# VectorE prepares three weight units and adds six early steps around the finish of group 13; gate products wait copy by copy

### What is the reference?

```python
# attention: 32 query heads of 16, 8 key heads, 512 positions, 2 sequences
scores = einsum('bqhd,bkhd->bhqk', q, k) / sqrt(16)
out = einsum('bhqk,bkhd->bqhd', softmax(scores), v).reshape(B, S, E)
...
def nf4_quant_dequant(w):                      # blocks of 64
    flat = w.reshape(-1, 64)
    absmax = max(abs(flat), axis=1, keepdims=True)
    normalized = flat / where(absmax == 0, 1.0, absmax)
    idx = searchsorted((NF4_CODE[:-1] + NF4_CODE[1:]) * 0.5, normalized)
    return (NF4_CODE[idx] * absmax).reshape(shape)
# feed-forward: w1, w2 are 1376 x 512, w3 is 512 x 1376
h = silu(x @ dq1.T) * (x @ dq2.T)
y = h @ dq3.T
```

### Which lines change?

The six last early steps (39 to 44, of the third early unit) are no longer added by GpSimd: ScalarE makes only their signs, without the scaled copy, the later of them into the idle buffer `XNT`, and VectorE adds them one after the other ahead of `finish(14)`. The statistics of x's first half and the preparation of units 1 to 3 stand ahead of `finish(13)` instead of behind it, and the multiplications `scaled(1)` to `scaled(3)`, which stood behind attention, follow each preparation. A gate product for w1 waits for the copy of w1's tile alone, the one for w2 for the second copy. The moved body of `scaled` is unchanged and left out below.

```diff
@@ -45,6 +45,7 @@
 EARLY = [(W12, 0), (W3, 0), (W3, 1)]
 LATE = [(W12, h) for h in range(1, NH)] + [(W3, k) for k in range(2, len(PAIRS))]
 EARLY_STEPS = EDGES_N * len(EARLY)
+POOL_STEPS = EARLY_STEPS - 6
 LATE_STEPS = EDGES_N * len(LATE)
 LEAD = 8
 
@@ -338,8 +339,8 @@
             sem(n) for n in ("max_ps", "max_read", "ms_ready", "mt_tr", "mt_ev", "ld_rows"))
         st_ps, exp_done, pv_done, os_ev, et_tr, et_used, x_attn = (
             sem(n) for n in ("st_ps", "exp_done", "pv_done", "os_ev", "et_tr", "et_used", "x_attn"))
-        am_done, w3_v, e_term, e_add, w3_dq, w3_tr, w3_ev, mark_done = (
-            sem(n) for n in ("am_done", "w3_v", "e_term", "e_add", "w3_dq", "w3_tr", "w3_ev", "mark_done"))
+        am_done, w3_v, e_term, e_add, w3_dq, w3_tr, w3_ev, mark_done, e_mark = (
+            sem(n) for n in ("am_done", "w3_v", "e_term", "e_add", "w3_dq", "w3_tr", "w3_ev", "mark_done", "e_mark"))
         edge_done = [sem("edge_done_a"), sem("edge_done_b")]
         nf_v, dq_done, dq_tr, dq_ev, gu_ps, silu_done, ht_done, y_ps, x_ffn = (
             sem(n) for n in ("nf_v", "dq_done", "dq_tr", "dq_ev", "gu_ps", "silu_done", "ht_done", "y_ps", "x_ffn"))
@@ -400,6 +401,12 @@
                 return buf[0:ht_rows(k)].rearrange("p (w e) -> p w e", w=2)
             n = sum(ht_rows(p) for p in PAIRS[k])
             return buf[:, 0:4 * n].rearrange("p (g h) -> p g h", g=4)
+
+        def early_mark(s):
+
+            if s < POOL_STEPS + 2:
+                return like(EMARK[:, s % 2], EARLY[s // EDGES_N])
+            return like(XNT[:, s - POOL_STEPS - 2, :], EARLY[s // EDGES_N])
 
         def half_of(a, w):
 
@@ -614,6 +621,26 @@
                 own.wait()
                 V.reciprocal(am[:, 3, :], am[:, 2, :]).then_inc(am_done, 1)
 
+            def scaled(h):
+
+                n = ht_rows(h)
+                b3 = WR[0:n, h % RING].rearrange("p w (b k) -> p (w b) k", k=BLK)
+                dve.wait_ge(am_done, h + 1)
+                V.tensor_tensor(b3, b3, AM[0:n, h % RING, 3].unsqueeze(2).broadcast_to([n, 2 * E // BLK, BLK]), ALU.mult)\
+                 .then_inc(nf_v, 1)
+
+            def early_edge(s):
+
+                u, i = divmod(s, EDGES_N)
+                acc = like(EACC[u % 2], EARLY[u])
+                dve.wait_ge(e_mark, s - POOL_STEPS + 1)
+                if s == POOL_STEPS:
+                    dve.wait_ge(e_add, adds_after(s - 1))
+                else:
+                    own.wait()
+                dst = codes(EARLY[u]) if i == EDGES_N - 1 else acc
+                own.step(V.scalar_tensor_tensor(dst, early_mark(s), float(STEPS[i]) / 2, acc, ALU.mult, ALU.add))
+
             def first_tile():
 
                 dve.wait_ge(am_done, 1)
@@ -672,25 +699,20 @@
                             row_max(n + 2, t, j)
                         if j == 0 and t and 0 <= n + 3 < NG:
                             evac_stack(n + 3, t - 1)
+                        if j == 0 and t == 0 and n == NG - 1:
+                            statistics(1, 0)
+                            for h in range(1, RING):
+                                prepare(h)
+                                scaled(h)
+                        if j == 0 and t == 0 and n == NG:
+                            for s in range(POOL_STEPS, EARLY_STEPS):
+                                early_edge(s)
                         if j == 0 and t == 0 and 0 <= n - 2:
                             finish(n - 2)
-                    if n == NG - 1:
-                        if t == 0:
-                            statistics(1, 0)
-                        else:
-                            prepare(t)
 
 
             dve.wait_ge(et_tr, NG)
             dve.wait_ge(pv_done, NG * TS_)
-
-            def scaled(h):
-
-                n = ht_rows(h)
-                b3 = WR[0:n, h % RING].rearrange("p w (b k) -> p (w b) k", k=BLK)
-                dve.wait_ge(am_done, h + 1)
-                V.tensor_tensor(b3, b3, AM[0:n, h % RING, 3].unsqueeze(2).broadcast_to([n, 2 * E // BLK, BLK]), ALU.mult)\
-                 .then_inc(nf_v, 1)
 
             def edge(t):
 
@@ -758,12 +780,12 @@
                     dve.wait_ge(x_ffn, n - NT + 1)
                 V.tensor_tensor(X[:, i, :], X[:, i, :], bank(6 + n % 2), ALU.add).then_inc(x_ffn, 1)
 
-            scaled(1)
             statistics(1, 1)
             dve.wait_ge(e_add, EDGES_N - 1)
             scale_codes(0, codes((W12, 0)))
             normalise(1)
-            dve.wait_ge(e_add, (EDGES_N - 1) * len(EARLY))
+            dve.wait_ge(e_add, (EDGES_N - 1) * 2)
+            own.wait()
             for p in range(4):
                 w3_finish_early(p)
             def finish_unit(unit):
@@ -781,7 +803,7 @@
                 for unit in LATE:
                     if t == LAST[unit] + 1:
                         finish_unit(unit)
-                for h in range(2, NH):
+                for h in range(4, NH):
                     if t == max(0, FIRST[W12, h] - 8):
                         scaled(h)
                     if h >= 4 and t == FIRST[W12, h] - 12:
@@ -987,7 +1009,7 @@
 
             def sums(lo, hi):
 
-                for s in range(lo, hi):
+                for s in range(lo, min(hi, POOL_STEPS)):
                     u, i = divmod(s, EDGES_N)
                     if i:
                         k = adds_after(s)
@@ -1139,11 +1161,15 @@
                     act.wait_ge(nf_v, 2)
                 if i == 0 and unit[0] == W3:
                     act.wait_ge(w3_v, 2)
-                if s >= 2:
+                if 2 <= s < POOL_STEPS + 2:
                     act.wait_ge(e_term, s - 1)
                 src = codes(unit)
-                made[s] = own.step(A.activation(like(EMARK[:, s % 2], unit), src, ACT.Sign, scale=float(SIGNS[i][0]),
-                                                bias=const("edge_bias", src.shape[0])[:, i:i + 1]))
+                ins = A.activation(early_mark(s), src, ACT.Sign, scale=float(SIGNS[i][0]),
+                                   bias=const("edge_bias", src.shape[0])[:, i:i + 1])
+                if s < POOL_STEPS:
+                    made[s] = own.step(ins)
+                else:
+                    ins.then_inc(e_mark, 1)
 
             def signs(lo, hi):
 
@@ -1153,6 +1179,8 @@
                         sign(0)
                     if s + 1 < EARLY_STEPS:
                         sign(s + 1)
+                    if s >= POOL_STEPS:
+                        continue
                     own.wait(made[s])
                     if i == 0:
                         dst = EACC[u % 2]
@@ -1526,13 +1554,14 @@
             def gate_up(h):
 
                 n = ht_rows(h)
-                pe.wait_ge(dq_ev, 2 * (h + 1))
                 if h == 0:
                     pe.wait_ge(ln_ev, 2 * NT)
                 for b in range(NB):
                     if h:
                         pe.wait_ge(ht_done, 2 * (h - 1) + b + 1)
                     for w in range(2):
+                        if b == 0:
+                            pe.wait_ge(dq_ev, 2 * h + w + 1)
                         for c in range(EC):
                             mm = T.matmul(bank(2 + 2 * w + b)[0:n], DQT[:, h % 2, w, c, 0:n], XNT[:, c, b * S:b * S + S],
                                           start=(c == 0), stop=(c == EC - 1))
```

### What did one profiled run look like?

How to read it: one execution, slowest core, us unless ns; L and a number is a source line. 1 busy time by engine, 2 the same in 40 slices (tenths; PEclk the granted TensorE clock), 3 DMA queues, 4 the chain that set the end, 5 groups by cost and what they waited for, 6 DMA issues and landing times. The chain is left out here.

```text
span 1330.1 us, 12092 instructions
## 1 busy us (share of the span) xinstructions
PE 1146.8 (86%) x3696; PEld 486.6 (37%) x3696; DVE 1114.5 (84%) x1284; ACT 795.4 (60%) x987; POOL 582.0 (44%) x454
## 2 busy tenths in 40 slices
PE   6868888887658788898789988889988999998998
PEld 3433333332224344343334333333433333343443
DVE  7877888887699999999856789999999999997311
ACT  1047888888698888898501367655665565642100
POOL 0275566664200000000000068998898999883000
PEclk9958999999888889998989979999999999999999
DMA  7000000000001000011000420100071012001000
GB/s 276 1 1 1 2 2 2 1 2 2 17 0 32 17 31 13 0 35 44 1 18 0 155 100 16 42 9 8 32 245 40 8 36 83 8 32 45 8 24 32
DMA packets 30991, 47.24 MB, mean 36 GB/s; under 512 B 8368, under 2 KB 16816, under 8 KB 30672
## 3 DMA queue, kind: packets, MB, share of 16 engines
q1 hardware_dynamic: 30928, 46.47, 10.2%
HBM read 44.10 MB, written 2.23 MB: 35 GB/s over the span
## 5 line engine op out<-in xcount | busy, mean ns | idle before, releaser
L1089 POOL TENSOR_TENSOR arena<-arena 128x1024 f32<-128x1024 f32 x128 | 300.1, 2358 | 45.5 <-DVE arena L866 44.9
L866 DVE TENSOR_TENSOR_SCAN arena<-psum,arena 128x1024 f32<-128x1024 f32 x128 | 290.1, 2277 | 1.5 <-POOL arena L1076 1.5
L1627 PE MATMUL psum<-arena 128*128 128x512 f32 x512 | 253.2, 609 | 15.8 <-POOL arena L1089 15.3
L1311 ACT ACTIVATE psum<-arena 128x512 f32<-128x512 f32 (+1 forms) x256 | 166.3, 682 | 154.3 <-DVE arena L866 153.4
L1177 ACT ACTIVATE arena<-arena 128x1024 f32<-128x1024 f32 (+2 forms) x210 | 223.8, 1106 | 51.6 <-DVE arena L710 38.0
L710 DVE SCALAR_TENSOR_TENSOR arena<-arena 128x1024 f32<-128x1024 f32 (+2 forms) x182 | 207.0, 1188 | 0.0
L641 DVE TENSOR_REDUCE arena<-psum 128x1 f32<-128x512 f32 x256 | 169.8, 685 | 41.2 <-PE psum L1423 38.8
L1537 PE MATMUL psum<-arena 128*128 128x512 f32 (+1 forms) x352 | 164.1, 627 | 17.4 <-ACT arena L1212 17.3
L982 POOL TENSOR_TENSOR arena<-arena 128x4 f32<-128x4 f32 x8 | 8.7, 1085 | 381.0 <-DVE arena L534 381.0
L1627 PEld LDWEIGHTS psum<-arena 128*128 128x128 f32 x512 | 95.6, 194 | 157.4 <-issue 107.6
L1128 ACT ACTIVATE arena<-psum 128x1024 f32<-128x1024 f32 x128 | 125.9, 1020 | 38.8 <-PE psum L1441 38.6
(11 more groups left out here) (154 smaller groups left out, 1485.6 us busy)
## 6 DMA issues: line engine op xcount, KB each, us to landing
arena<-rows SPq DMA_DIRECT2D x32, 512.0 KB, 7.5
arena<-w SPq DMA_DIRECT2D x20, 256.0 KB, 3.0
arena<-w_in SPq DMA_DIRECT2D x16, 256.0 KB, 2.7
arena<-w_out SPq DMA_DIRECT2D x4, 1024.0 KB, 5.5
arena<-w SPq DMA_DIRECT2D x1, 2752.0 KB, 17.4
arena<-x SPq DMA_DIRECT2D x2, 1024.0 KB, 8.4
arena<-arena SPq DMA_DIRECT2D x128, 1.0 KB, 1.7
arena<-w_in SPq DMA_DIRECT2D x1, 2048.0 KB, 8.0
```

What stands on the lines that cost most here:

```text
L866: V.tensor_tensor_scan(HF_[:, q % HN, :], bank(2 + 2 * (q % 2), 2), db.rearrange("p n t -> p (n t)"), 0.0, ALU.mult, ALU.add).then_inc(sca ...
L1089: G_.tensor_tensor(G[q % GN], HF_[:, q % HN, :], CR[:, 2 * p:2 * p + 2, :].rearrange("p n t -> p (n t)"), ALU.mult)\
L1311: A.activation(psum[:, at_ + h:at_ + S], D[k % 2][:, h:S], ACT.Exp, scale=AC[:, NS * (k % DC) + n:NS * (k % DC) + n + 1]).then_inc(da_done, 1)
L1627: mm = T.matmul(bank(YS), ident, G[q % GN][:, h * S:h * S + S], start=False, stop=(p == PER - 1 and h == 1))
```

### How fast was the old version?

| | before |
|---|---|
| time, median of 3 runs | 1333.72 us (1332.59 to 1334.98) |
| profiled execution: its time / its span | 1331.91 / 1330.1 us |
| DVE busy | 1114.5 us (84%) |
| PE busy | 1146.8 us (86%) |
| ACT busy | 795.4 us (60%) |
| POOL busy | 582.0 us (44%) |
| L710, adds of the late steps (DVE) | 207.0 us in 182, 1188 ns each |
| L999, adds of the early steps (POOL) | 98.8 us in 42, 2353 ns each |
| L1177, signs of the late steps (ACT) | 223.8 us in 210, 1106 ns each |
| L1537, gate products (PE) | 164.1 us in 352, 627 ns each |

### What did the forecast say?

It took ScalarE as nearly saturated at attention's end and VectorE as the bound of the weight stage behind it: 3 us plus 3.5 us plus 0, together 6.5 off 1333.7, gave 1327.2 us, between 1323.5 and 1331.5.

### Faster or slower?

The edit saved 0.89% of the run time.

| | before | after |
|---|---|---|
| time, median | 1333.35 us (1332.59 to 1334.98, 4 runs) | 1319.56 us (1319.1 to 1320.28, 4 runs) |
| profiled execution: its time / its span | 1331.91 / 1330.1 us | 1320.02 / 1318.1 us |

The kernel is 13.8 us faster at the median; the ratio is 0.9911 with a 95% interval of 0.9888 to 0.9935. I forecast 1327.2 us, from 1323.5 to 1331.5: the direction held, the size did not.

The account below looks back on a forecast made before the run.

Parts of the forecast that it names:

- The fill of VectorE's 11.7 us gap and the early finishes: End of the attention loop: preparations and multiplications fill VectorE's idle time before group 13's finish; group 15's finish starts 3 us sooner.
- six adds in the place of the preparations of weight units: VectorE between finishes 13 and 14: six adds, 7.0 us, replace 8.2 us, so finish 14 can start about 1.2 us earlier.
- fewer copies on ScalarE: ScalarE at attention's end: six scaled copies of about 1 us go, so its last exponentials end some 3 us sooner.
- Three multiplications off VectorE's list: Weight stage behind attention: VectorE no longer does three multiplications there, 3.5 us more gained.
- The finer wait of the gate products: Gate products in the weight stage: TensorE is released earlier but does not bind there, so 0 gained.
- VectorE alone bounds that stage: Weight stage behind attention: VectorE sets the pace, busy 262.10 of 266 us, so its 3.5 us saving counts in full.

### Why the size was wrong

**The main cause of the 13.8 us:** about 7 to 8 us are work taken off the lists of VectorE and ScalarE, where the prediction had 6.5; about 5 us more come from TensorE's clock at the end of the weight stage, for which the prediction had no term. In the profiled pair the work from VectorE's statistics behind the weight stage to the next layer's first convolution took 18.99 us before, with TensorE granted 0.50 of full speed for some 14 us, and 13.94 us after, at 1.00.

**The fill of VectorE's 11.7 us gap and the early finishes: right, and worth more than forecast.** The forecast was that the finish of group 15 comes 3 us sooner, by six adds in the place of the preparations of weight units and by fewer copies on ScalarE (a finish is the last division and add of an attention group, 15 the last group). It came 3.3 us sooner in an execution that had started 0.6 us late, so 3.9 us. With the early adds put back on GpSimd the kernel was 4.2 to 4.3 us slower, where runs with the same clock at the end of the weight stage, by their times, are compared. The adds were underpriced, 7.87 us for six instead of 7.0, which cost nothing: the last finish still waited 0.73 us for TensorE.

**Three multiplications off VectorE's list, 3.5 us: right.** From the finish of group 15 to the scaling of the last full unit of w3, near the end of the weight stage, the kernel gained 3.0 us more (3.27 to 6.30). With the preparations and multiplications moved and the early adds left on GpSimd it gained 3.3 to 3.7 us.

**The finer wait of the gate products, 0: right.** With the coarse wait, for both copies, put back the kernel took 1320.0 us against 1319.56.

**The step that failed: "VectorE alone bounds that stage", with TensorE's part put at 0.** This was read from the stretch of 366 to 632 us, and holds there. From about 660 to 702 us VectorE waits for TensorE at nearly every add, and TensorE's speed is the time. Before the change its clock fell to half behind a gap of 2.49 us, in which it waits for VectorE's statistics and adds: four products took 3.75 us instead of 1.96, sixteen transposes 3.83 instead of 2.56, the next layer's first eight products 5.64 instead of 3.67. That makes up the 5.05 us between 18.99 and 13.94. Another 1.24 us came ahead of the gap from 32 products that took 16.91 us before, at a granted clock of 0.83, and 15.67 after, at 0.89. What shows the cost is the kernel before with two spare products in that gap: no work was taken from any list, in the profiled execution the clock stayed at 1.00 and the stretch took 13.87 us, and the median fell from 1332.35 to 1328.56 us. That is less than 5 us, and the profiled execution was the fastest of ten; how the others ran there is not shown.

**What it does to the comparison.** 43 further runs of the kernel before lie in two bunches 5.3 us apart (33 around 1332.8, 10 around 1327.5), the four it was compared by all in the upper one; the changed kernel's four lie all in its lower one (1319.1 to 1320.3), and the same kernel with the coarse wait has five there and one at 1325.2. Every profiled execution that lay high had the low clock behind the gap, and every one that lay low had not. Lower against lower the change is worth 1327.5 - 1319.6 = 7.9 us; nearly all of the rest of the 13.8 us is the bunch that the runs fell into. With 33 of 43 high, all four of before lie high in about a third of such draws (an estimate, 33/43 to the fourth power), so luck has a share in the size. The changed kernel's own runs also lie high less often, which is no luck of these four.

**What stays open:** why it falls so much less often in the changed kernel. The gap has the same length and the same twelve products before it in both. The runs narrow it down: with the six early adds on VectorE, delays and the coarse wait included, 27 of 30 executions lie in their lower bunch; with these adds on GpSimd 17 of 67 do, and only 2 of 10 where the preparations were moved and the adds were not. So it goes with the place of the early adds, through the time that they save or otherwise. In the profiled executions the gap opened at 676.8 to 679.6 us where the clock stayed up and at 682.0 to 687.6 where it fell. Delays put on VectorE moved the gap in time; with 1.2 us in the kernel before five of ten runs lay high, with 3.6 us in the changed kernel none of ten, and at these counts neither settles it. The Trainium skill, "TensorE: Matmul & The Clock Gate", Part 1, says that the gate's observation runs freely and does not start over with the kernel; two bunches of times from one kernel fit that, but no run here tests it.

### What carries over to other kernels?

Ask stage by stage which engine sets the pace, down to the last 40 us of a stage: where TensorE does, look at its gaps and at the granted clock behind them, since here a gap of 2.49 us was followed by a low clock that cost 5 us. Run the kernel before often enough to see whether its times form one bunch or two, before a difference of half a per cent is put down to a change. A gap that has to stay can be filled with spare products: here two of them took 3.8 us off the median.

### What did the hardware show?

A VectorE step can wait for GpSimd inside its own duration, where no column of idle time shows it. The last add of a finish, 0.42 us alone, took 1.85 us before the change (at 327.60), when this add of GpSimd ran beside it:

```profile
326.82 2.35 POOL L999 TENSOR_TENSOR arena<-arena 128x1024 f32<-128x1024 f32 x1 [5.05 <-ACT arena L1165]
```

With the early adds left on GpSimd the statistics, preparations and multiplications took 16.2 us instead of 12.1. Moving the last adds away from GpSimd therefore also shortened what VectorE did meanwhile. The Trainium skill, "SBUF — State Buffer", "SBUF: two separate sides", describes a port pair that the two share and that one of them holds for a whole instruction; the traces agree, with 3.04 us for a multiplication of 1.22 us beside an add of GpSimd.

TensorE's clock showed only two levels here, 0.50 and 1.00, and the same 2.49 us gap was followed by the low one in three profiled kernels and by the high one in four others.
